# Causal attention: maxima run three query blocks ahead, the mask is added on VectorE, and the sums are spread by one matmul

### Which function is being tuned?

```python
c_q = x @ W_dq                                  # 256 -> 64
Q = (c_q @ W_uq).reshape(B, S, 16, 16)
c_kv = x @ W_dkv                                # 256 -> 64
K = (c_kv @ W_uk).reshape(B, S, 16, 16)
V = (c_kv @ W_uv).reshape(B, S, 16, 16)
scores = jnp.einsum('bqhd,bkhd->bhqk', Q, K) / math.sqrt(16)
scores = jnp.where(jnp.tril(ones((S, S), bool)), scores, -jnp.inf)
attn = jax.nn.softmax(scores, axis=-1)
out = jnp.einsum('bhqk,bkhd->bqhd', attn, V).reshape(B, S, 256)
return out @ W_o

x = x + 0.5 * ffn(layernorm(x)); x = x + attn(layernorm(x)); x = x + 0.5 * ffn(layernorm(x))
```

### Which lines change?

The maxima of query block 3 are no longer computed a whole unit ahead: they belong to the slot of the unit itself, before its step 24, while those of blocks 0 to 2 stay in the slot before. The prologue so ends after block 2, and the last slot has chunks. The causal mask of a chunk is added by VectorE in a fused add and maximum (tensor_tensor_reduce) against WIDE, in place of a small matmul into the bank. "flip" and "norm" become "sums": one matmul with a matrix of ones that spreads each head's sum over its 32 rows, then a reciprocal of the 512 columns and a multiply. The plan has new costs, and products, values and output items stand at other steps. GpSimd and SyncE follow the same new order.

```diff
@@ -138,7 +138,7 @@
 
         ident = const[:, C_ID:C_ID + P]
         mean_w = const[:, C_MEAN:C_MEAN + P]
-        identb, causal_qb, causal_kb = maskb[:, 0, :], maskb[:, 1, :], maskb[:, 2, :]
+        identb, causal_kb = maskb[:, 0, :], maskb[:, 1, :]
 
 
         cut = Cut(layer_space)
...
@@ -205,17 +205,18 @@
         WV = cau.take(CH * CD)
         WQ = [cau.take(2 * P + HG * CD) for _ in range(2)]
         WO = [cau.take(D) for _ in range(2)]
+        JUNK = [cau.take(BLK, BF16) for _ in range(3)]
+        WIDE = cau.take(BLK, BF16)
         MXP = cau.take(16 * 4).rearrange("p (g c) -> p g c", c=4)
         NM = cau.take(16)
         AC = cau.take(BLK)
-        RC = cau.take(BLK)
-        RS16 = cau.take(16)
         ON = cau.take(BLK)
         VS = [cau.take(16 * HG * VW).rearrange("p (t h n) -> p t h n", t=16, h=HG) for _ in range(2)]
         XS = [cau.take(2 * BLK).rearrange("p (s n) -> p s n", s=2) for _ in range(2)]
         HM = cau.take(2 * BLK).rearrange("p (s n) -> p s n", s=2)
         assert cau.at <= OWN_CAUSAL
         HI = c_h.rearrange("p (s n) -> p s n", s=2)
+        sums_of_heads = WD[:, 0, :]
         MS = c_ms.rearrange("p (r h k) -> p r h k", r=4, k=2)
         late = Cut(late_space)
         PR = late.take(2 * HG * BLK).rearrange("p (b h n) -> p b h n", b=2, h=HG)
...
@@ -380,40 +380,42 @@
                     continue
                 if qb == 3:
                     end = -1
-                early[end + 2].append(("flip", qb, which))
-                late[end + 2].append(("norm", qb, which))
-                late[end + 3].append(("out", qb, 0, which))
-                early[end + 4].append(("out", qb, 1, which))
+                early[end + 2].append(("sums", qb, which))
+                early[end + 3].append(("out", qb, 0, which))
+                late[end + 3].append(("out", qb, 1, which))
             if kind != LAST:
                 for m in range(4):
                     for pair, t in enumerate(prod_at[m]):
                         late[t].append(("prod", m, pair))
-                if kind == PROLOGUE:
-                    late[0] += [("first", 0), ("first", 1)]
                 for half, t in enumerate(vals_at):
                     late[t].append(("vals", half))
 
-            pe_cost = {"flip": 0.55, "norm": 0.55, "out": 0.95, "prod": 1.0, "first": 1.0, "vals": 2.0, "maxima": 0.6}
-            dve_cost = {"flip": 0.8, "norm": 0.7, "out": 0.7, "split": 0.5}
-            chunks = [[(r, kc, pair) for r in range(4) for kc in range(qb + 1) for pair in range(2)] for qb in range(4)]
+            pe_cost = {"sums": 0.9, "flip": 0.68, "norm": 0.58, "out": 0.95, "prod": 0.9, "first": 0.9, "vals": 1.9, "maxima": 0.55}
+            dve_cost = {"sums": 1.35, "flip": 0.95, "norm": 0.75, "out": 0.75, "split": 0.75}
+            mine = {PROLOGUE: (0, 1, 2), LAST: (3,)}.get(kind, (3, 0, 1, 2))
+            chunks = {qb: [(r, kc, pair) for r in range(4) for kc in range(qb + 1) for pair in range(2)] for qb in mine}
 
             def load(cost, t):
                 return sum(cost.get(x[0], 0) for x in early[t] + late[t])
 
             def main_load(t):
                 qb, kt = STEPS[t]
-                return 0 if kind == PROLOGUE else 1.35 * (1 - max(kt - 4 * qb, 0) / 4) + (0.3 if kt >= 4 * qb else 0)
-
-            for share in range(15, 160):
+                if kind == PROLOGUE:
+                    return 0
+                part = 1 - max(kt - 4 * qb, 0) / 4
+                return 2 * (0.25 + 0.17 * part) + 0.2 + 0.8 * part + (0.46 if kt >= 4 * qb else 0)
+
+            def ready(qb):
+                return 0 if kind != PROLOGUE and qb == 3 else prod_at[qb][-1] + 3
+
+            for share in range(60 if kind == LAST else 15, 160):
                 full = [[] for _ in STEPS]
                 step_time = share / 20
-                if kind == LAST:
-                    break
                 t, i, pe_free, dve_free = -1, 0, 0.0, 0.0
                 added = [[] for _ in STEPS]
-                for qb in range(4):
+                for qb in mine:
                     for c in chunks[qb]:
-                        while t < len(STEPS) - 1 and (pe_free <= 0 or dve_free <= 0 or qb and t <= prod_at[qb][-1] + 1):
+                        while t < len(STEPS) - 1 and (pe_free <= 0 or dve_free <= 0 or t < ready(qb)):
                             t += 1
                             pe_free = min(pe_free, 0) + step_time - load(pe_cost, t) - main_load(t)
                             dve_free = min(dve_free, 0) + step_time - load(dve_cost, t)
@@ -421,8 +423,8 @@
                             break
                         full[t].append(("chunk", i, qb) + c)
                         part = 1 if c[1] < qb else (c[0] + 1) / 4
-                        pe_free -= 0.27 * part + (0.12 if c[1] == qb else 0)
-                        dve_free -= 2 * (0.08 + 0.53 * part)
+                        pe_free -= 0.2 + 0.2 * part + (0 if c[1] == qb else 0)
+                        dve_free -= 2 * (0.16 + 0.533 * part)
                         i += 1
                     if t >= len(STEPS) - 1:
                         break
...
                 plan_.append(out + mine[k:])
             return plan_
 
-        PROD_AT = ((33, 34), (0, 1), (6, 7), (14, 15))
-        VALS_AT = (2, 9)
-
-        FIRST_PROD_AT = ((20, 22), (1, 1), (4, 4), (8, 8))
-        FIRST_VALS_AT = (0, 6)
+        PROD_AT = ((4, 6), (12, 14), (17, 19), (26, 29))
+        VALS_AT = (9, 23)
+
+        FIRST_PROD_AT = ((0, 0), (0, 0), (3, 3), (8, 8))
+        FIRST_VALS_AT = (10, 12)
         PLANS = [slot_plan(kind) for kind in range(5)]
 
 
         RING = (4, 5, 6)
         PV = 7
-        BANKS_OF = dict(chunk=2, flip=1, norm=1, out=1)
+        BANKS_OF = dict(chunk=2, sums=1, out=1)
         RINGED = [[it for items in plan_ for it in items if it[0] in BANKS_OF] for plan_ in PLANS]
         USES = [[(it, k) for it in items for k in range(BANKS_OF[it[0]])] for items in RINGED]
         N_FULL = [len(items) for items in RINGED]
...
@@ -965,12 +970,11 @@
                 def item(kind, v, par, it):
 
                     what = it[0]
-                    if what in ("first", "prod"):
-                        m, pair = (0, it[1]) if what == "first" else it[1:3]
-                        at = v + 1 if what == "prod" and m == 0 else v
-                        q = WQ[1 - par] if what == "prod" and m == 0 else WQ[par]
+                    if what == "prod":
+                        m, pair = it[1:3]
+                        q = WQ[par]
                         if m == pair == 0:
-                            wait_alone(pe, c_ct, at + 1)
+                            wait_alone(pe, c_ct, v + 1)
                         take_turn(kind, v, it)
                         for s in range(2):
                             rows = slice(DC * s, DC * s + DC)
@@ -988,21 +992,19 @@
                     elif what == "chunk":
                         _, i, qb, r, kc, pair = it
                         w = BLK if kc < qb else (r + 1) * P
+                        at, par = (v - 1, 1 - par) if qb == 3 else (v, par)
                         if (r, kc) == (0, 0):
 
-                            wait_alone(pe, c_split, v * 8 + (2 * qb + pair + 1))
+                            wait_alone(pe, c_split, at * 8 + (2 * qb + pair + 1))
                         take_ring(kind, v, it)
                         for h in range(2):
                             rows = slice(KR * h, KR * h + KR)
                             last = mm(banks[:, ring_bank(kind, it, h), 0:w], QT[par][pair][rows, (4 * qb + r) * P:(4 * qb + r + 1) * P],
-                                      KTc[par][pair][rows, kc * BLK:kc * BLK + w], start=True, stop=(kc < qb))
-                        if kc == qb:
-                            for h in range(2):
-                                last = mm(banks[:, ring_bank(kind, it, h), r * P:(r + 1) * P], identb, causal_qb, start=False, stop=True)
+                                      KTc[par][pair][rows, kc * BLK:kc * BLK + w], start=True, stop=True)
                         last.then_inc(dve_full, 1)
                     elif what == "maxima":
                         m = it[1]
-                        pe.wait_ge(m_chain, v * 12 + 3 * m + 3)
+                        pe.wait_ge(m_chain, (v - 1 if m == 3 else v) * 12 + 3 * m + 3)
                         take_turn(kind, v, it)
                         bank = banks[:, turn_bank(kind, it), :]
                         for r in range(4):
@@ -1015,18 +1017,11 @@
                     _, qb = it[0:2]
                     take_ring(kind, u + 1 if it[-1] == "own" else u + 2, it)
                     bank = banks[:, ring_bank(kind, it), :]
-                    if it[0] == "flip":
+                    if it[0] == "sums":
 
                         pe.wait_ge(acc_kept, u * 4 + qb + 1)
-                        for r in range(4):
-                            last = nc.tensor.transpose(bank[:, r * P:(r + 1) * P], AC[:, r * P:(r + 1) * P], ident)
```

(152 more changed lines are left out.)

### What does the profiler show before the change?

The page is one execution under the profiler, slowest core; times in us unless marked ns, Lnnn a source line. Parts: engine busy times, 40 slices in busy tenths (PEclk is TensorE's granted clock), DMA queues, the critical chain, the costliest instruction groups (busy, mean ns, idle before and its releaser), DMA issues. The chain is left out here.

```text
span 4564.6 us, 81209 instructions
## 1 busy us (share of the span) xinstructions
PE 3968.2 (87%) x25960; PEld 2780.4 (61%) x25960; DVE 2899.0 (64%) x6186; ACT 2254.5 (49%) x4507; POOL 1593.7 (35%) x1316
## 2 busy tenths in 40 slices
PE   5999899799989667888888888887999897999897
PEld 4788777688867423333333333336888676888775
DVE  3888744788844345665665665616888545888644
ACT  2666643566643112545445445554666434666542
POOL 1666400566600151223223223105666103666200
PEclk8999999899999856998998989998999998999998
DMA  3000000000000100000000000020000100000002
GB/s 130 1 0 0 22 23 0 14 0 0 0 7 0 40 1 1 2 2 1 3 2 1 3 2 1 2 88 1 0 0 0 45 0 14 1 0 0 7 0 74
DMA packets 40341, 55.80 MB, mean 12 GB/s; under 512 B 17969, under 2 KB 31809, under 8 KB 39361
## 3 DMA queue, kind: packets, MB, share of 16 engines
q1 hardware_dynamic: 40128, 53.11, 3.4%
HBM read 39.98 MB, written 12.59 MB: 12 GB/s over the span
## 5 line engine op out<-in xcount | busy, mean ns | idle before, releaser
L1606 DVE TENSOR_REDUCE arena<-banks 128x1 f32<-128x512 f32 (+3 forms) x1280 | 722.6, 606 | 390.7 <-PE banks L673 367.8
L1313 ACT ACTIVATE late_space<-banks 128x1024 f32<-128x1024 f32 (+3 forms) x640 | 557.9, 895 | 473.0 <-PE banks L673 468.4
L1176 ACT ACTIVATE local_space<-local_space 128x256 f32<-128x256 f32 x1024 | 506.4, 496 | 396.6 <-DVE local_space L1463 396.6
L1718 POOL TENSOR_TENSOR local_space<-local_space 128x1024 f32<-128x1024 f32 x128 | 301.4, 2354 | 625.6 <-DVE local_space L1411 625.6
L673 PE MATMUL banks<-local_space 64*128 64x256 f32 (+1 forms) x6144 | 505.5, 316 | 3.5 <-DVE local_space L1434 3.5
L673 PE MATMUL banks<-c_k,c_q 64*128 64x512 f32 (+3 forms) x1280 | 343.0, 522 | 183.5 <-DVE arena L1606 176.4
L673 PEld LDWEIGHTS banks<-local_space 64*128 64x128 f32 (+1 forms) x6144 | 413.4, 155 | 65.6 <-issue 46.6
L673 PEld LDWEIGHTS banks<-c_k,c_q 64*128 64x128 f32 x1280 | 146.7, 207 | 439.6 <-issue 433.9
L673 PE MATMUL banks<-late_space,arena 128*32 128x512 f32 (+4 forms) x2824 | 409.4, 598 | 3.9 <-POOL late_space L1794 3.9
L1802 POOL CAST c_h<-arena 128x1024 fp32r<-128x1024 f32 x66 | 68.5, 1038 | 921.1 <-ACT arena L1292 921.1
L1720 POOL TENSOR_TENSOR local_space<-local_space,half_neg 128x16 f32<-128x16 f32 x128 | 374.4, 2925 | 23.2 <-DVE local_space L1444 23.2
(11 more groups left out here) (145 smaller groups left out, 8072.7 us busy)
## 6 DMA issues: line engine op xcount, KB each, us to landing
resid<-XB SPq DMA_DIRECT2D x2, 4098.0 KB, 12.3
layer_space<-in_tables SPq DMA_DIRECT2D x4, 2048.0 KB, 15.7
layer_space<-in_L_ffn_wqkv SPq DMA_DIRECT2D x4, 1536.0 KB, 11.0
XB<-resid SPq DMA_DIRECT2D x12, 512.0 KB, 7.5
layer_space<-in_L_ffn_w SPq DMA_DIRECT2D x8, 640.0 KB
late_space<-in_L_attn_x SPq DMA_DIRECT2D x8, 512.0 KB, 4.8
out<-late_space SPq DMA_DIRECT2D x8, 512.0 KB, 2.9
mlp_space<-in_L_ffn_w SPq DMA_DIRECT2D x20, 128.0 KB
```

What stands on the lines that cost most here:

```text
L1176: nc.scalar.activation(S[:, h, :], S[:, h, :], ACT.Exp, bias=MX[:, h:h + 1], scale=-1.0, accum_out=SUM[:, h:h + 1]).then_inc(p_done, 1)
L1313: nc.scalar.activation(PR[:, t % 2, 2 * hp:2 * hp + 2, 0:w], banks[:, b:b + 2, 0:w], ACT.Exp, scale=CSCALE).then_inc(act_free, 1)
L1606: nc.vector.reduce_max(MXP[:, g, kc:kc + 1], banks[:, ring_bank(kind, it, h), 0:w], AX.X).then_inc(dve_free, 1)
L1718: gt(QK, T1, T2, ALU.add).then_inc(qk_sum, 1)
```

### How fast was the old version?

| | |
|---|---|
| time, median of 3 | 4563.37 us (4559.11 to 4565.65) |
| the profiled execution | 4566.75 us, span 4564.6 us |
| TensorE matmuls busy | 3968.2 us (87%) |
| VectorE busy | 2899.0 us (64%) |
| ScalarE busy | 2254.5 us (49%) |
| GpSimd busy | 1593.7 us (35%) |
| mean granted TensorE clock | 0.934 |

### Did it help?

The edit cost 1.2% of the run time.

The changed kernel takes 4617.89 us (median of 4, 4611.32 to 4623.24), the one before 4564.51 us: a ratio of 1.0118, 95% interval 1.0101 to 1.0136. It is 53 us slower, where 4475 us were forecast. The profiled execution has a span of 4609.2 us at a mean granted clock of 0.931.

The account below looks back on a forecast made before the run. The prediction took TensorE's in-order stream to bound a whole slot of the causal stage. It summed 4563 - 135 (savings) + 10 (accumulator reads) + 40 (reciprocals) = 4478 us, and predicted 4475 us, range 4405 to 4530.

Parts of the forecast that it names:

- the price of the reciprocal: Causal stage: each of 32 long reciprocals was charged 1.3 us of TensorE, about 40 us in all.
- the gain of the rest: Mask matmuls, spread and edges: 7 x 15 + 30 = 135 us saved, against 10 us added for VectorE's accumulator reads.
- The length of the reciprocal: VectorE, end of a query block: growing from 16 to 512 columns, the reciprocal takes some 3.6 us.
- What it costs TensorE: No chunk freed during the reciprocal, output matmul one step later waits: 1.3 us for each of 32, about 40 us.
- The mask matmuls: Masked chunks on TensorE: each loses a matmul pair of 0.29 us, 32 per slot, 9 us saved per slot.
- The spread: Whole slots: spreading chunks over the steps takes back 6 of the 20 idle us of a slot.
- The edges: Block 3's chunks leave the prologue (50 us); last slot gets 32 chunks (16 to 22 us); about 30 us net gain.
- The sum: Whole kernel: 4563 - 135 + 10 + 40 = 4478 us, predicted as 4475 us.
- The strongest way to the other side: Reciprocal with multiply stops TensorE 4.3 us, 32 times (138 us); spread saves nothing; about 4618 us; slower given 0.06.

### Why was the prediction wrong?

The main cause of the slowdown is how the longer reciprocal meets the new plan. The reciprocal of 512 columns holds VectorE for 3.36 us, and the plan, which reckons 1.35 us for it and the multiply, puts chunks close behind it and the first output matmul at the start of the next step. TensorE goes in order and stands at one or the other, for up to 4.0 us, and in the 4 us after such a wait the mean granted clock was 0.57. With the reciprocal alone replaced by a copy the kernel took 4508.2 us (0.9886 of before), 106 us less by the ratios; with all reciprocals in place, but chunks and output matmuls moved off them, 4509.8 us (0.9885). The changed kernel is at 1.0118. The forecast had missed in two places of about equal size, the price of the reciprocal and the gain of the rest; by the forecast's own sum either alone would have left the kernel a little faster than before, at 4549 or 4546 us.

- **The length of the reciprocal: right.** From 203 ns for 8 and 257 ns for 16 columns 3.6 us were worked out for 512; it took 3.36, 6.3 ns per column over the 16-column one.
- **What it costs TensorE: the first step that failed.** The forecast charged 1.3 us for each of 32, 40 us, a figure that it drew from no row. Taking the reciprocals out gave back 106 us by the ratios, 3.3 us for each, and in the trace of six slots 87 us for 24. It was right that no chunk is freed meanwhile and that the output matmul waits, but the price was guessed without looking for what stands next in TensorE's order. It is not a property of the reciprocal: put alone into the kernel before, where the output matmuls stand half a step later and four chunks per slot stand between the sums and them instead of seven, the new end of a block cost 0.4% (18 us).
- **The clock: left out.** The same 4846 matmul records took 850 us in six slots of the changed kernel and 823 with the reciprocal replaced by a copy, 27 of the 87 us gained; the other 60 were idle time. With chunks away, moving the output matmuls later gained 106 us, 52 of them idle and 54 busy time (mean clock 0.91 against 0.86), but between the slowest execution of the one kernel and the quickest of the other. Moving the output matmuls alone gained 37 us, 34 idle and 3 busy. So a stall cost its length and from almost nothing to as much again. In the changed kernel the 4 us after a 3.89 us wait had a clock of 0.57, the 5 us ahead, in which TensorE's last matmuls before the wait lie, 1.00.
- **The mask matmuls: over-sized, the second step that failed.** 9 us per slot were forecast, 63 us in seven, less 10 for VectorE. Putting them back cost (in a pair of runs that both had the old end of a query block, with flip, short reciprocal and norm) 0.8% or 38 us. In six slots TensorE had 384 matmul records fewer and 27 us less busy time (819 against 846 us), not 55, at a mean clock of 0.92 against 0.95, and it waited 120 instead of 110 us for VectorE's maxima, which cost 83 ns more each for the masked ones. The trace with the mask matmuls is of the fastest of its seven executions, so the traces show less than the medians: their spans lie 29 us apart, the medians 40.
- **The spread: over-sized, part of the same step.** 6 us per slot, 42 in seven, were forecast, and 30 for the order's edges. Without the new end of a query block and without the new mask, order and spread together gave 0.4%, 19 us in the whole kernel, instead of 72. In the profiled execution of that kernel, its fastest, six slots took 997.7 us instead of 1014.3, at most 3 us for each; the first slot was 8 us longer. So less than half of the 6 us is seen, and at the median little of it is left.
- **The edges: right in kind.** The prologue got about 54 us shorter (50 forecast) and the last slot 26 us longer (16 to 22 forecast); with the old end of a query block the last slot grew by only 13.
- **The sum.** The change with the old end of a query block brings 57 us (4500.9 us, 0.9875) instead of 125, and the new end takes 111 instead of 40. The strongest way to the other side that the prediction named, each reciprocal stopping TensorE for its full 4.3 us with the multiply and the spread saving nothing, gave 4618 us, and 4617.9 were measured. Its mechanism is near what happened, but that the figure fits to the microsecond is luck: it charged 138 us where 106 to 111 were measured, had no clock in it, and counted the mask's gain and the edges' in full.

### What carries over to other kernels?

Before an instruction on a side engine gets longer, read what the in-order engine has next that needs that side engine, and move all of it: moving the chunks alone gave 1 part in 1,000, which is noise, the output matmuls alone 14, both 23. A plan built on hand-entered costs has to have the cost of the new instruction measured (4.3 us stood against 1.35), but the right cost alone is no cure: it moved only the chunks. And a wait of some microseconds on TensorE can cost more than its length where its clock falls after it; here the addition lay between a tenth of the idle time and all of it.

### What did the runs show of the hardware?

- The multiply with both inputs in SBUF took 691 ns at best, 938 ns on average and 1802 ns at worst, where the old one with an input in PSUM took 686 to 690 ns. In this stretch of the changed kernel it starts together with a GpSimd instruction and takes 1.80 us:

```profile
2485.64 1.26 POOL L1808 TENSOR_TENSOR c_q<-arena 128x512 fp32r<-128x512 f32 x1 [0.18 <-POOL arena L1806]
2485.64 1.80 DVE L1633 TENSOR_TENSOR arena<-arena 128x512 f32<-128x512 f32 x1
2486.86 1.72 POOL L1809 TENSOR_TENSOR c_k<-arena 128x512 fp32r<-128x512 f32 x1
```

  The Trainium skill, page "SBUF — State Buffer", section "SBUF: two separate sides", says that a VectorE operation with two SBUF inputs and a GpSimd operation reading SBUF take one shared port pair in turn, each for its whole length. The trace agrees: 1.80 us is close to the 1.26 us of the one and the 0.69 us of the other together (1.95), and GpSimd's next instruction is longer too (1.72 against a median of 1.28 us). Over 32 multiplies that is 8 us of VectorE ((938 - 691) ns x 32), a small part here.
- The fused add and maximum costs what the plain reduction does (422 against 420 ns for 256 columns) with a separate read of 83 ns.
- VectorE 10% busier in a slot (689 against 625 us in six) cost 0.4% where the second chunk and the output matmuls stood further behind the long instruction; in the changed kernel, just as busy (699 us), the reciprocals cost 2.3%. The busy share told nothing of the price.
